# A new order of the jobs that share one PSUM bank, and of every engine's queue

### What does this kernel compute?

```python
x = L0_attn_hidden
# attn: x = x + global_latent_attn(rmsnorm(x)); x = x + local_gqa_attn(rmsnorm(x))
x = x + _layernorm(_L0_attn_ref(_layernorm(x), ...))
# ffn: gate = fp4(x) @ fp4(w_gate).T; y = fp4(x) @ fp4(w_up).T
#      h = silu(gate) * y; return fp4(h) @ fp4(w_down).T
x = x + _layernorm(_L0_ffn_ref(_layernorm(x), w_gate, w_up, w_down))
```

### Which lines change?

Only numbers in the plan, the order in `SHARED` and the list `BUSY` change; no operation of the computation is added, removed or resized. In `SHARED`, the twelve weight turns, before in two blocks of six, are spread in groups of one to four: four ahead of the first projection `wo`, one after the first item's second-attention turn, three ahead of `wo` 3, and four around `turn_z` 0. `turn2` 1 comes after `qkv2` 2, the two `output` jobs are split by `turn2` 3, `turn_z` 1 comes after `gate_up` 1, and `down` 0 comes ahead of `turn_h` 2; on TensorE it now stands between `gate_up` 9 and 10. `BUSY` goes from 18 groups with 57 products to 21 groups with 61; its first group moves from 141 to 190 in the plan. The plan numbers of nearly all jobs of all engines change too; the diff shows those of the jobs on the shared bank.

```diff
 PLAN = dict(
...
-    weight_turn=(143.19, 146.66, 150.23, 154.53, 158.33, 160.2, 178.52, 181.25, 184.64, 186.84, 188.26, 189.55),
+    weight_turn=(79.74, 82.98, 91.16, 94.39, 123.43, 141.34, 144.3, 147.91, 173.68, 176.4, 179.19, 186.27),
...
-    wo=(92.5, 97.36, 125.6, 163.18, 187.35),
+    wo=(98.48, 103.29, 126.41, 153.17, 187.32),
...
-    turn_x1=(101.68, 104.5, 127.64, 165.18, 189.05),
+    turn_x1=(107.62, 110.42, 128.43, 157.36, 189.45),
...
-    qkv2=(107.3, 110.93, 130.39, 166.82, 190.24),
+    qkv2=(113.21, 116.83, 132.25, 160.94, 191.37),
...
-    turn2=(114.54, 122.58, 139.64, 174.4, 195.32),
+    turn2=(120.42, 135.78, 138.78, 167.58, 196.97),
...
-    output=(170.37, 172.38, 192.07, 210.77),
+    output=(164.47, 170.57, 190.47, 210.08),
...
-    turn_z=(191.55, 192.97, 207.47, 228.12),
+    turn_z=(181.7, 196.47, 205.84, 228.38),
...
-    zT_copy=(192.18, 193.59, 208.2, 228.94),
+    zT_copy=(183.95, 197.1, 206.48, 230.16),
...
-    gate_up=(194.07, 197.66, 201.24, 205.67, 209.33, 213.3, 217.91, 221.5, 222.74, 229.01, 231.41, 233.82),
+    gate_up=(188.23, 192.68, 197.74, 201.65, 206.91, 210.99, 214.76, 218.93, 220.15, 225.97, 231.29, 233.7),
...
-    down=(240.35, 245.7, 250.71, 256.04),
+    down=(228.87, 240.17, 248.5, 254.41),
...
-    y=(245.15, 252.36, 254.62, 259.85),
+    y=(234.09, 244.76, 253.0, 258.39),
...
-    busy=(141.179, 189.049, 197.659, 201.239, 203.239, 209.329, 210.769, 213.299, 217.909, 221.499, 227.609, 229.009, 237.129,
-        238.939, 240.349, 245.699, 250.709, 256.039),
+    busy=(190.469, 192.679, 197.739, 201.649, 203.619, 210.079, 210.989, 214.759, 218.929, 220.149, 222.699, 225.969, 228.869,
+        231.289, 233.699, 236.829, 240.169, 245.869, 248.499, 251.699, 254.409),
...
 )
...
 
-SHARED = ([("kv", 0), ("kv", 1), ("turn_past", 0), ("kv", 2), ("turn_past", 1), ("kv", 3), ("turn_past", 2), ("turn_past", 3)]
-          + [("wo", 0), ("wo", 1), ("turn_x1", 0), ("turn_x1", 1), ("qkv2", 0), ("qkv2", 1), ("turn2", 0), ("turn2", 1)]
-          + [("wo", 2), ("turn_x1", 2), ("qkv2", 2), ("turn2", 2)] + turns(0, 1, 2, 3, 4, 5)
-          + [("wo", 3), ("turn_x1", 3), ("qkv2", 3), ("output", 0), ("output", 1), ("turn2", 3)] + turns(6, 7, 8, 9, 10, 11)
-          + [("turn_z", 0), ("turn_z", 1)] + [("gate_up", m) for m in range(8)] + [("turn_h", n) for n in range(4)] + [("down", 0), ("down", 1)])
-
-
-
-BUSY = [(4, 15), (3, 19), (2, 19), (2, 19), (2, 19), (3, 20), (2, 20), (4, 20), (5, 20), (4, 20), (4, 20), (2, 20), (3, 20), (2, 20),
-        (2, 20), (6, 20), (3, 20), (4, 20)]
+SHARED = [("kv", 0), ("kv", 1), ("kv", 2), ("turn_past", 0), ("kv", 3), ("turn_past", 1), ("turn_past", 2), ("turn_past", 3),
+          ("weight_turn", 0), ("weight_turn", 1), ("weight_turn", 2), ("weight_turn", 3), ("wo", 0), ("wo", 1), ("turn_x1", 0),
+          ("turn_x1", 1), ("qkv2", 0), ("qkv2", 1), ("turn2", 0), ("weight_turn", 4), ("wo", 2), ("turn_x1", 2), ("qkv2", 2), ("turn2", 1),
+          ("turn2", 2), ("weight_turn", 5), ("weight_turn", 6), ("weight_turn", 7), ("wo", 3), ("turn_x1", 3), ("qkv2", 3), ("output", 0),
+          ("turn2", 3), ("output", 1), ("weight_turn", 8), ("weight_turn", 9), ("weight_turn", 10), ("turn_z", 0), ("weight_turn", 11),
+          ("gate_up", 0), ("gate_up", 1), ("turn_z", 1), ("gate_up", 2), ("gate_up", 3), ("gate_up", 4), ("gate_up", 5), ("gate_up", 6),
+          ("gate_up", 7), ("turn_h", 0), ("turn_h", 1), ("down", 0), ("turn_h", 2), ("turn_h", 3), ("down", 1)]
+
+
+
+BUSY = [(2, 19), (2, 19), (2, 19), (2, 19), (2, 19), (7, 20), (2, 20), (2, 20), (2, 20), (2, 20), (2, 20), (2, 20), (2, 20), (2, 20),
+        (2, 20), (4, 20), (3, 20), (8, 20), (4, 20), (3, 20), (4, 20)]
 
 
 def build(nc, t, out):
```

More of the change, by code:

```diff
@@ L68 @@
     clear=(0.0,),
[L69 to L122, removed]
@@ L123 @@
-    item_quotients=(89.23, 95.02, 106.46, 118.33, 141.12, 184.21),
-    wo=(92.5, 97.36, 125.6, 163.18, 187.35),
[L125 to L128, removed]
-    turn_x1=(101.68, 104.5, 127.64, 165.18, 189.05),
-    x1T_copy=(105.59, 129.86, 165.83, 189.72),
-    qkv2=(107.3, 110.93, 130.39, 166.82, 190.24),
-    qkv2_copy=(108.75, 112.57, 132.6, 169.05, 191.65),
@@ L133 @@
[L133 to L140, removed]
-    turn2=(114.54, 122.58, 139.64, 174.4, 195.32),
-    q2_copy=(115.8, 123.7, 176.62, 196.61),
@@ L143 @@
-    k2_copies=(116.47, 124.23, 140.48, 177.15, 197.6),
-    take_late=(139.68, 150.33, 156.19, 183.28, 187.26, 207.57),
-    weight_turn=(143.19, 146.66, 150.23, 154.53, 158.33, 160.2, 178.52, 181.25, 184.64, 186.84, 188.26, 189.55),
-    weight_copy=(145.42, 147.76, 151.9, 156.76, 159.52, 162.43, 180.18, 183.47, 186.01, 187.45, 188.87, 190.16),
-    window_quotients=(151.22, 157.07, 189.31, 209.27),
-    output=(170.37, 172.38, 192.07, 210.77),
-    x2=(171.38, 173.38, 193.94, 211.85),
-    moments0=(172.08, 174.75, 195.13, 213.75),
@@ L151 @@
[L151 to L158, removed]
@@ L159 @@
-    turn_z=(191.55, 192.97, 207.47, 228.12),
-    zT_copy=(192.18, 193.59, 208.2, 228.94),
-    gate_up=(194.07, 197.66, 201.24, 205.67, 209.33, 213.3, 217.91, 221.5, 222.74, 229.01, 231.41, 233.82),
[L162 to L169, removed]
-    down=(240.35, 245.7, 250.71, 256.04),
-    moments2=(243.76, 248.81, 253.32, 258.56),
-    root2f=(244.48, 250.61, 254.04, 259.27),
-    y=(245.15, 252.36, 254.62, 259.85),
-    dequantise_hv=(250.43,),
-    busy=(141.179, 189.049, 197.659, 201.239, 203.239, 209.329, 210.769, 213.299, 217.909, 221.499, 227.609, 229.009, 237.129,
-        238.939, 240.349, 245.699, 250.709, 256.039),
+    fold=(2.56, 6.59),
@@ new lines @@
+    ones=(3.14, 5.85),
+    scale_w1=(4.32, 7.5),
+    centre=(5.27, 7.81),
+    fold_copy=(5.4,),
+    centre_w1=(6.72, 8.84),
+    qkv=(9.03, 11.11, 12.42, 13.71, 15.0),
+    moments=(9.34, 23.21, 27.77, 29.82, 32.63),
+    qkv_copy=(10.93, 12.55, 13.84, 15.51, 16.65),
+    square=(11.59, 13.21, 14.5, 16.17, 17.31),
+    masks=(11.63,),
+    rotate=(12.75, 14.43, 15.57, 18.27, 21.48),
+    token_factor=(13.32, 27.05, 29.35, 33.05, 36.87),
+    lengths=(13.92, 17.26, 17.77, 20.97, 27.26),
+    root=(14.98, 17.9, 18.85, 21.61, 27.9),
@@ new lines @@
+    values=(15.36, 17.34, 20.89, 21.31, 23.29),
+    rot=(15.77, 17.76, 19.32, 21.73, 23.71),
+    unit_k=(16.79, 18.78, 20.34, 22.75, 28.8),
+    unit_q=(16.79, 20.05, 20.51, 22.75, 29.36),
+    turn=(17.45, 22.15, 22.92, 30.09, 37.29),
+    q_copy=(18.43, 24.38, 24.81, 32.32, 39.54),
+    k_copies=(19.42, 26.01, 26.64, 35.43, 40.09),
+    scores=(18.37, 27.85, 31.41, 36.15, 39.18, 42.98, 49.03, 53.36, 58.24, 63.45, 66.67, 70.03, 72.53, 75.02, 77.5, 80.71, 83.95,
+        86.43, 88.91, 92.13, 95.36, 99.38, 101.9, 105.32, 108.11, 110.91, 114.54, 118.14, 121.19, 124.17, 127.31, 130.03, 133.56,
+        136.56, 139.12, 142.08, 144.79, 148.41, 150.59, 154.05, 156.24, 158.7, 162.25, 165.36, 168.35, 171.46, 174.18, 176.97,
+        179.69, 184.08, 199.22, 203.62),
@@ new lines @@
+    exps=(22.28, 30.22, 33.55, 37.42, 41.33, 47.31, 51.4, 55.55, 61.49, 64.72, 67.94, 71.3, 73.81, 76.29, 78.77, 81.99, 85.22,
+        87.7, 90.18, 93.4, 97.51, 100.69, 103.21, 106.63, 109.41, 112.2, 115.83, 119.63, 122.73, 125.42, 128.56, 131.28, 134.83,
+        137.91, 140.37, 143.33, 146.94, 149.6, 152.74, 155.28, 157.49, 160.04, 163.52, 166.61, 169.66, 172.71, 175.76, 178.3,
+        181.83, 185.28, 201.36, 204.81),
+    residual=(24.62, 30.77, 31.53, 32.29, 38.62),
+    sums=(26.71, 33.42, 38.06, 46.1, 50.17, 52.26, 57.14, 60.26, 62.35, 64.59, 67.81, 68.93, 71.41, 73.68, 76.16, 78.64, 81.86,
+        85.09, 87.57, 90.05, 93.27, 97.38, 100.56, 104.18, 106.5, 109.28, 112.07, 115.7, 119.3, 122.31, 125.29, 128.93, 131.15,
+        134.68, 137.68, 140.24, 143.2, 146.81, 149.47, 152.61, 155.12, 157.86, 159.82, 163.37, 166.48, 169.47, 172.58, 175.3,
+        178.09, 182.2, 185.15, 186.76, 204.68, 206.35),
@@ new lines @@
+    scale_w2=(34.81,),
+    take_own=(36.06, 48.61, 59.53, 66.07),
+    select=(40.72, 42.46, 46.07),
+    kv=(41.2, 45.2, 47.26, 55.38),
+    kv_copy=(43.45, 46.71, 49.75, 57.68),
+    past_square=(44.22, 49.43, 53.52, 59.99),
+    past_values=(44.22, 48.15, 50.55, 58.48),
+    rotate_past=(44.22, 47.73, 50.56, 58.48),
+    past_lengths=(45.25, 49.88, 54.09, 61.03),
+    past_rot=(45.38, 48.74, 52.16, 59.66),
+    past_root=(46.2, 50.69, 55.05, 63.61),
+    past_unit=(46.84, 51.36, 55.68, 64.25),
@@ new lines @@
+    turn_past=(51.29, 59.38, 61.38, 65.69),
+    past_k_copies=(52.39, 60.17, 62.48, 66.8),
+    round_weights=(57.25, 58.13, 61.85, 63.83, 64.69, 65.44, 68.15, 68.99, 69.42, 69.96, 72.79, 73.54, 74.16, 77.02, 77.45, 78.0,
+        78.86, 79.61, 82.37, 83.23, 83.66, 84.2, 85.06, 85.81, 88.57, 89.43, 89.86, 90.4, 95.84, 96.59, 97.21, 98.07, 103.79,
+        105.35, 106.68, 107.43, 113.95, 114.81, 117.31, 117.85, 121.13, 121.88, 126.08, 126.94, 127.96, 128.95, 129.81, 130.56),
+    scale_weights=(66.2, 74.29, 80.36, 86.56, 97.34, 108.18, 122.63, 131.31),
@@ new lines @@
```

(55 more changed lines are left out.)

### What does the profiler show before the change?

How to read it: one execution, slowest core, us unless ns; L and a number is a source line. 1 busy time by engine, 2 the same in 40 slices (tenths; PEclk the granted TensorE clock), 3 DMA queues, 4 the chain that set the end, 5 groups by cost and what they waited for, 6 DMA issues and landing times.

```text
span 278.2 us, 6385 instructions; the slowest of 8 cores (274.8 to 278.2 us)
## 1 busy us (share of the span) xinstructions
PE 231.5 (83%) x2078; PEld 132.4 (48%) x2078; DVE 180.4 (65%) x432; ACT 152.9 (55%) x274; POOL 95.8 (34%) x118
## 2 busy tenths in 40 slices
PE   7895895998787786998997899998888896898782
PEld 7563353553232324555452544443364474666561
DVE  0599866259999879889513323047766587878852
ACT  2175377254767646688786267878555622552220
POOL 3089899133556614255822000010140104043100
PEclk9999799599999979999999799999999999999998
DMA  5997090000000000000000000000000000000010
GB/s 129 297 330 249 19 263 35 2 0 2 0 2 0 2 2 2 2 2 1 4 2 0 0 2 4 0 2 0 4 0 1 2 1 0 2 0 0 20 38 22
DMA packets 4896, 10.07 MB, mean 36 GB/s; under 512 B 448, under 2 KB 2560, under 8 KB 4736
## 3 DMA queue, kind: packets, MB, share of 16 engines
q1 hardware_dynamic: 4592, 9.40, 11.1%
q10 hardware_dynamic: 272, 0.26, 0.5%
HBM read 9.14 MB, written 0.52 MB: 35 GB/s over the span
## 4 chain that ended last, share of the span: by engine, by line
PE 46%; DVE 17%; issue 15%; ACT 9%; POOL 7%; DMA 3%; SPq 1%; DVEq 1%; ACTq 0%; POOLq 0%
PE PS L648 15%; PE PS L710 10%; PE PS L858 7%; ACT probs L958 5%; PE PS L879 4%; DMA xb<-in_xb 3%; POOL small L1417 2%; DVE SB L1172 2%; PE PS L539 2%; PE PS L805 2%; DVE taken L1164 2%; PE PS L596 2%; DVE ARENA L222 2%; PE PS L785 1%; PE PS L831 1%
## 5 line engine op out<-in xcount | busy, mean ns | idle before, releaser
L958 ACT ACTIVATE probs<-PS 128x1024 f32<-128x1024 f32 (+1 forms) x104 | 97.4, 988 | 49.9 <-PE PS L648 49.7
L710 PE MATMUL PS<-probs,vals 128*32 128x512 f32 (+3 forms) x496 | 57.7, 552 | 7.8 <-DVE taken L1164 3.1
L240 POOL TENSOR_TENSOR ARENA<-ARENA 128x528 f32<-128x528 f32 (+2 forms) x14 | 18.3, 1310 | 49.3 <-DVE ARENA L232 47.9
L539 PE MATMUL PS<-averages 128*128 128x128 f32 x162 | 25.4, 304 | 2.4 <-POOL eps L1395 1.4
L539 PEld LDWEIGHTS PS<-averages 128*128 128x128 f32 x162 | 23.3, 216 | 4.7 <-issue 3.5
L858 PE MATMUL PS<-wgu,ARENA 128*128 128x352 f32 x64 | 20.9, 467 | 4.7 <-DVE ARENA L1339 4.1
L648 PE MATMUL PS<-q,kpast 32*128 32x256 f32 (+1 forms) x384 | 23.0, 360 | 1.8 <-ACT probs L958 1.5
L710 PEld LDWEIGHTS PS<-probs,vals 128*32 128x32 f32 (+1 forms) x496 | 11.0, 108 | 26.9 <-issue 24.8
L648 PEld LDWEIGHTS PS<-q,kpast 32*128 32x128 f32 x384 | 16.0, 184 | 12.0 <-issue 11.9
L648 PE MATMUL PS<-qsel,kpast 32*128 32x256 f32 (+1 forms) x288 | 17.3, 360 | 4.2 <-ACT probs L958 4.1
L648 PEld LDWEIGHTS PS<-qsel,kpast 32*128 32x128 f32 x288 | 12.1, 184 | 14.5 <-issue 14.3
(11 more groups left out here) (152 smaller groups left out, 404.6 us busy)
## 6 DMA issues: line engine op xcount, KB each, us to landing
ARENA<-in_xkT SPq DMA_DIRECT2D x3, 512.0 KB, 11.1
ARENA<-in_xk SPq DMA_DIRECT2D x3, 512.0 KB, 12.3
ARENA<-in_w_gu SPq DMA_DIRECT2D x1, 1408.0 KB, 8.6
ARENA<-in_w_dn SPq DMA_DIRECT2D x1, 704.0 KB, 10.1
xb<-in_xb SPq DMA_DIRECT2D x1, 640.0 KB, 7.8
ARENA<-in_xbT SPq DMA_DIRECT2D x1, 512.0 KB, 8.8
out<-xb SPq DMA_DIRECT2D x4, 128.0 KB, 1.7
w<-in_l_wqkv SPq DMA_DIRECT2D x1, 384.0 KB, 10.6
```

The source lines that it names most:

```text
L240: return eng.tensor_tensor(x, m, x, ALU.subtract)
L539: pe.matmul(PS[:, bank, 0:P], averages[:], averages[:], start=True, stop=True)
L710: return pe.matmul(dst, lhs, rhs, start=start, stop=stop, skip_group_check=True)
L958: act.activation(probs[:, n % PBUFS, 2 * side:2 * side + 2, 0:w], PS[:, b:b + 2, 0:w], ACT.Exp, scale=SCALE).then_inc(exp_done, 1)
```

### How fast was the old version?

| what | before |
|---|---|
| median time of 3 runs | 280.45 us |
| the profiled execution | 279.75 us |
| its span on the slowest core (6) | 278.2 us |
| spans of the 8 cores | 274.8 to 278.2 us |
| TensorE (PE) busy | 231.5 us, 83% |
| VectorE (DVE) busy | 180.4 us, 65% |
| ScalarE (ACT) busy | 152.9 us, 55% |
| GpSimd (POOL) busy | 95.8 us, 34% |
| TensorE waiting for exponentials (L958) before scores (L648) | 9.9 us, 16 times |

### Did it help?

New time over old: 0.985, so faster.

The changed kernel takes 276.15 us (median of 4 runs, 275.83 to 278.27), against 280.34 us before (4 runs): ratio 0.985, 95% interval 0.982 to 0.988. Medians here are over all executions of a kernel, while ratios leave out those in which the cores of one die were granted less clock and took longer, so a median and a ratio can differ a little.

What follows compares the result with a forecast made beforehand. The prediction saw no single bounding engine: TensorE at 160 to 180 us, VectorE towards the end. From 280.45 us it took 0.6 (earlier gate product) and 1.5 (down product), added 0.5 (idle products): 278.85 us, range 276.8 to 281.1.

Steps and rivals of the forecast that it cites:

- The limit in each stage: Whole kernel: no single engine bounds it; TensorE does at 160 to 180 us, VectorE leads at 240 to 260 us.
- Weight turns out of full stretches, 2 to 3 us of head start: Ahead of the first gate product: five turns leave, 3.3 us of TensorE; product 2 to 3 us earlier, 0.6 us survives.
- Nearly free: Flexible bursts: four weight turns, 0.66 us each, cost almost nothing where TensorE waits for ScalarE at every burst.
- The idle products, at most 1 us: Ahead of the first local burst: removed idle products give at most 1 us of their 1.73 us.
- The first down product leaving the tail, 1.5 us: Kernel's end: first down product, moments and final sum leave, 3.04 us on TensorE, about 1.5 us on VectorE; 1.5 us counted.
- The way to a slower kernel: At 96.37 us the third weight turn waits for its chunk; near the end, the early down product delays the last tile's rounding.
- The price of 282 us: Whole kernel: forecast time if the third weight turn's wait and the later rounding of the last tile make it slower.
- Three more groups of idle products, 0.5 us: Added idle products, four products more: cost some 0.5 us.

### Why the time fell by 4.2 us, and why the prediction missed

**The main cause.** Before, TensorE waited on one small job some 45 us into the kernel: transposes of the first group of past keys stood in its queue 2.7 to 5.3 us on the eight cores (3.7 us in the mean) before GpSimd had their input (3.17 us on core 6, until 48.95 us), and scores and sums that needed nothing from them stood behind. On every core the granted clock fell to the lower level before the wait ended, so the products right behind it ran at half speed: on core 6 scores took 2.09 us instead of 1.15. Together this made every later burst about 4.7 us late. The change puts key products and a burst's scores ahead of the transposes. The diff has this in `SHARED`, where `kv` 2 now stands ahead of `turn_past` 0 (and `kv` 3 ahead of `turn_past` 1); the list of moves in words above it leaves it out. That swap, made alone in the kernel before, took 274.42 us (ratio 0.979, 0.977 to 0.981); the whole change took 276.15 us (ratio 0.985, 0.982 to 0.988); the change with the order of the first 62 us put back came to a ratio of 0.997 (0.994 to 1.000). So the early order carries the gain, and the swap by itself gives more than the whole. How much of the 4.7 us is the wait and how much the clock was not separated by a run.

The Trainium skill, page "PSUM — Partial Sum Buffer", section "Engine vs sequencer instructions", states that matmuls start and complete in program order. The trace agrees: sums at 49.97 us start only behind the transposes at 48.95 us.

On the clock, the page "TensorE: Matmul & The Clock Gate" of the Trainium skill, section "What's actually happening", has two states, 1.2 GHz for an idle array and 2.4 GHz for a busy one. The trace agrees: 0.50 granted from 48 to 54 us in the kernel before, over the end of the wait and behind it (core 6), and 1.00 in the same stretch with the swap.

**The missing term: the step that failed.** The prediction added up what five weight turns, some idle products and the first down product would save, and put everything else at nothing. Its sum has no term for 40 to 60 us, where one wait held the queue and cost 4.7 us. That it said "faster" came true by a route that it did not contain.

**The limit in each stage: not enough, and one of them misread.** The prediction said that TensorE bounds the stretch at 160 to 180 us; it is as full after the change (19.21 of 20 us). It said that VectorE leads from 240 to 260 us with 16.14 us, but in the same row TensorE is busy 16.41 us; after the change the two have 18.34 and 15.46 us.

**Weight turns out of full stretches, 2 to 3 us of head start: wrong.** Five turns moved alone gave 280.38 us (ratio 1.001, 0.999 to 1.003), and bursts 36 to 51 came 0.8 to 1.1 us later, not earlier. All twelve turns stand ahead of the first gate product in both plans, so none left that work. "Nearly free" among the flexible bursts held for four of them: 0.3 us by burst 23. There TensorE does not wait for ScalarE at every burst, as the prediction had it, but 8 times between 60 and 101 us on core 6, 4.1 us in all. No time was saved where the turns left. In the changed kernel the first gate product did move, by 16 us rather than 2 to 3 (207.79 to 191.82 us on core 6), yet the local burst that follows stands 17.8 us instead of 15.7 behind the one before it.

**The idle products, at most 1 us: not separated.** The gap ahead of the first local burst fell from 8.8 to 3.7 us, and with the projection and norms of the halo tile put back two bursts later, as before (276.90 us in all), it was 5.2 us. The idle products that left it took 1.73 us; what made the remainder was not isolated. This gain, 5.1 us, only pays back what bursts 17 to 35 lose in the changed kernel.

**The first down product leaving the tail, 1.5 us: some 0.5 us, and outweighed by the clock.** It did leave, from 253.03 to 239.69 us, but from the exponentials of the last burst to the end it takes 61.1 us instead of 59.5, in the mean over the cores. Here TensorE is granted less clock than before. The windows of the changed kernel on core 5 show it (stretch, length, busy us by engine, granted clock, DMA):

```profile
215.00:225.00 10.00, 7.39 (x35) 5.38 (x33) 6.89 (x18) 3.17 (x11) 1.49 (x1) 0.84 0.00 1
225.00:235.00 10.00, 8.14 (x24) 5.43 (x24) 5.37 (x14) 2.78 (x9) 1.57 (x2) 0.64 0.00 0
```

With the swap alone (core 6), where this tail has the old order and its old length:

```profile
215.00:225.00 10.00, 8.14 (x52) 5.93 (x50) 7.59 (x20) 3.81 (x12) 0.00 (x0) 1.00 0.00 1
225.00:235.00 10.00, 7.62 (x36) 5.29 (x36) 7.76 (x21) 3.95 (x12) 3.16 (x2) 1.00 0.00 0
```

A group of four gate instructions took 2.25 and 2.69 us there in the changed kernel, against 1.20 us at 217.91 us. The kernel with the first 62 us put back has the same order behind them, and some of its cores kept the clock, such as core 0:

```profile
215.00:225.00 10.00, 8.91 (x70) 5.85 (x68) 6.70 (x17) 3.88 (x11) 0.21 (x1) 1.00 0.01 2
225.00:235.00 10.00, 6.98 (x32) 4.92 (x32) 8.40 (x22) 3.67 (x12) 3.06 (x2) 1.00 0.00 0
```

The length of the tail, from the exponentials of the last burst to the end, goes with the clock granted from 215 to 235 us:

| late order | mean clock, 215 to 235 us | cores | tail, us |
|---|---|---|---|
| of before | 1.00 | 8 | 59.4 to 59.6 |
| of the change | 1.00 | 3 | 58.9 to 59.0 |
| of the change | 0.91 | 7 | 59.9 to 60.7 |
| of the change | 0.83 | 4 | 61.1 to 61.2 |
| of the change | 0.74 | 2 | 62.8 to 62.9 |

The last four rows are the cores of two kernels, the changed one and the one with the first 62 us put back. So at full clock the new tail is some 0.5 us shorter, a third of the 1.5 us, and in the changed kernel the lower clock costs about 2.1 us on top, by the difference of 61.1 and 59.0 us. Cores are compared here; no run changed the clock by itself, and why it fell is open.

**The way to a slower kernel: right as a mechanism, wrong as an outcome.** The prediction named the third weight turn as what could hold TensorE for a weight chunk, and it does, for 1.03 us; bursts 18 and 19 are 4.0 us apart instead of 2.7, and the same 1.3 us appear with five turns moved alone. It also said that the down product ahead of two gate products makes the last tile's rounding start later. It does: on the cores that kept the full clock the gate products end 33.1 us behind the last burst's exponentials instead of 30.6, and the rounding starts 38.1 us behind them instead of 35.9. The larger loss came at burst 23, not named: the second projection waits 2.6 us for VectorE on all eight cores (1.7 us with the swap alone), and bursts 22 and 23 are 7.4 us apart instead of 5.0. Here too the clock fell: from 105 to 109 us it was 0.57 to 0.91 in the changed kernel, and 1.00 with the swap alone.

```profile
105.28 1.90 PE L787 MATMUL PS<-wo,mix 128*128 128x256 f32 x4 [2.62 <-DVE mix L1197]
```

The projection took 1.90 us in this row (core 0), against 1.10 us before. Between the first item's quotients and the second's, VectorE's new order has four weight-rounding steps instead of two; that this makes the wait is argued from the order, not tested. The price of 282 us left out the early wait, which outweighs all this.

**Three more groups of idle products, 0.5 us: open.** No run isolates them; with four products more than before, the clock still fell from 215 to 235 us.

### What carries over to other kernels?

Before pricing a new order, list the waits of the engine that feeds all others over the whole span, and ask of each what stands ready behind it: one wait of 2.7 to 5.3 us, for a job that the work behind it did not need, cost 4.7 us to the end. A large gap later in the trace may be a place where two orders differ and still pay nothing; whether a lead reaches the end is seen by comparing the start of every burst across the two kernels. When a replanned order wins, undo it by stage, because here one swap of it won 5.9 us and the rest gave 1.7 us of that back.

### What did the runs show that I had not expected?

A wait can cost TensorE more than its length. On core 6 the wait was 3.17 us, and the granted clock was 0.50 from 48 to 54 us: transposes 1.08 us instead of 0.66, eight sums 1.94 instead of 1.07, sixteen scores 2.09 instead of 1.15. These three lines add 2.2 us, worked out from the rows. How long the low clock lasts differs: on core 5, after a wait of 4.0 us, it was back at 1.00 from 52 us on. All eight cores had 0.52 to 0.76 granted from 48 to 55 us before, and all had 1.00 from 44 to 55 us with the swap.

A lead that is won early can last to the last instruction over more than 200 us of work tuned for another timing: with the swap alone the lead changed by no more than 0.5 us between burst 7 and the end.
